# A transposed block moved from ScalarE to VectorE, value products placed between scores, and a store cut into batches

## The edit

Of every second head (j = 1 and 3) VectorE copies block 2 as well as block 3, in the second small attention alone. Its value products are issued singly: one behind the transposes of block 2 and one behind those of block 3, in heads 2 and 3. The last SwiGLU stores each batch of x as soon as it is summed, on SyncE's queue, and the phase that stored all of x is gone.

```diff
-        on_dve = () if decay else (3,)
+        on_dve = [() if decay else (2, 3) if j % 2 else (3,) for j in range(HG)]
...
                     for j in range(HG):
 
                         k, jt = (0, j - 2) if j >= 2 else (1, j + 2)
+                        if before and j == 2:
+                            pe.wait_ge(v_spread, st.n(1))
                         for blocks, turned in (((0, 1), (0, 1)), ((2,), (2,)), ((3,), (3,))):
                             if now:
                                 scores(st.n(0), st.slot(0, 2), j, blocks)
                             if st.has(k):
                                 transposes(st.n(k), jt, turned)
-                        if before and j >= 2:
-                            if j == 2:
-                                pe.wait_ge(v_spread, st.n(1))
+                            if not decay and before and j >= 2 and blocks[0] >= 2:
+                                product(st.n(1), st.slot(1, 2), st.slot(1, 4), 2 * j - 6 + blocks[0])
+                        if decay and before and j >= 2:
                             for kb in (2 * j - 4, 2 * j - 3):
                                 product(st.n(1), st.slot(1, 2), st.slot(1, 4), kb)
...
-                        if kb in on_dve:
+                        if kb in on_dve[j]:
                             continue
...
-                    for kb in on_dve:
+                    for kb in on_dve[j]:
                         dve.wait_ge(tr_ready, 16 * (n - 1) + 4 * j + kb + 1)
...
+                if out_tiles is not None:
+                    for n in range(1, B + 1):
+                        tiles = slice((n - 1) * TB, n * TB)
+                        sp.wait_ge(out_added, n)
+                        sp.dma_start(out_tiles[:, tiles, :], g.x_all[:, tiles, :]).then_inc(out_stored, 16)
+                    sp.wait_ge(out_stored, 16 * B)
...
-        with Phase(nc, "end") as ph:
-            stored = ph.sem("stored")
-            with nc.Block() as block:
-                @block.sync
-                def _(sp):
-                    sp.dma_start(out.rearrange("(t p) d -> p t d", p=P), g.x_all[:]).then_inc(stored, 16)
-                    sp.wait_ge(stored, 16)
```

More of the change, by code:

```diff
@@ L1942, in _, with integer_swiglu @@
                 rows.finish(pool)
-def integer_swiglu(nc, g, name, packed, w, ahead):
+def integer_swiglu(nc, g, name, packed, w, ahead, out_tiles):
     C = HID // P
@@ L1970, in integer_swiglu @@
                                 "acc_done"))
-        out_ready, out_added = ph.sem("out_ready"), ph.sem("out_added")
+        out_ready, out_added, out_stored = ph.sem("out_ready"), ph.sem("out_added"), ph.sem("out_stored")
         rows = RowStats(ph, g) if first else None
@@ L2719, in build @@
                                         a["ln_gamma"], a["ln_beta"])
-                integer_swiglu(nc, g, "ffn5", a["ffn_w"], w, ahead)
+                integer_swiglu(nc, g, "ffn5", a["ffn_w"], w, ahead, None)
                 linear_attention(nc, g, "lin", ahead)
-            integer_swiglu(nc, g, "ffn7", a["ffn_w"], w, None)
-        with Phase(nc, "end") as ph:
-            stored = ph.sem("stored")
-            with nc.Block() as block:
-                @block.sync
-                def _(sp):
-                    sp.dma_start(out.rearrange("(t p) d -> p t d", p=P), g.x_all[:]).then_inc(stored, 16)
-                    sp.wait_ge(stored, 16)
+            integer_swiglu(nc, g, "ffn7", a["ffn_w"], w, None,
+                           out.rearrange("(t p) d -> p t d", p=P))
 def pack(gate, up, down):
```

## The computation

```python
def _L1_attn_a_ref(x, Wqkv, Wout, Wpos, coeffs):
    ...
    pos_bias = jnp.einsum('ijf,hf->hij', pos_feat, Wpos)
    qkv = jnp.einsum('bsd,ed->bse', x, Wqkv)
    q, k, v = jnp.split(qkv, 3, axis=-1)
    ...
    logits = jnp.einsum('bihd,bjhd->bhij', q, k) * scale + pos_bias[None]
    attn = jax.nn.softmax(logits, axis=-1)
    out = jnp.einsum('bhij,bjhd->bihd', attn, v).reshape(B, S, D)
    return jnp.einsum('bsd,ed->bse', out, Wout)

def _L1_ffn_ref(x, w_gate, w_up, w_down):
    ...
    h = jax.nn.silu(gate) * up
    return jnp.einsum('bsh,dh->bsd', h, wd)

x = x + _L1_ffn_ref(_layernorm(x, axis=-1), L1_ffn_w_gate, L1_ffn_w_up, L1_ffn_w_down)
return x
```

## Baseline

| what | us |
|---|---|
| median of three runs | 3944.79 (3940.9 to 3946.11) |
| profiled execution, span from first to last instruction | 3937.9 |
| stretch 2891.6 to 3427.0, the second small attention: length | 535.40 |
| busy there: TensorE, ScalarE, VectorE | 525.64, 520.70, 447.98 |
| granted TensorE clock there | 0.99 |
| final store, from issue to landing | 8.9 |

### Its profile

How to read it: one execution, slowest core, us unless ns; L and a number is a source line. 1 busy time by engine, 2 the same in 40 slices (tenths; PEclk the granted TensorE clock), 3 DMA queues, 4 the chain that set the end, 5 groups by cost and what they waited for, 6 DMA issues and landing times. The chain is left out here.

```text
span 3937.9 us, 57523 instructions
## 1 busy us (share of the span) xinstructions
PE 3409.9 (87%) x18424; PEld 2101.7 (53%) x18424; DVE 3005.3 (76%) x6990; ACT 2470.1 (63%) x4540; POOL 1247.9 (32%) x990
## 2 busy tenths in 40 slices
PE   6888888787976999999999997879799999968875
PEld 3555555565753555555555554657466666643433
DVE  7999999756875776777777774668778888759994
ACT  4888888645742555556556554457379999852325
POOL 1000000144532665665665664445400000030111
PEclk9999999988996999999999998889899999988877
DMA  4222212113336666666666661134332222210000
GB/s 138 54 46 53 52 34 31 32 45 102 138 133 81 87 88 86 84 87 89 82 88 89 85 86 21 50 111 138 116 107 48 37 40 48 31 36 0 1 1 22
DMA packets 206308, 265.33 MB, mean 67 GB/s; under 512 B 95749, under 2 KB 107334, under 8 KB 205883
## 3 DMA queue, kind: packets, MB, share of 16 engines
q1 hardware_dynamic: 196282, 240.66, 34.6%
q0 software_dynamic: 9728, 20.99, 1.6%
HBM read 102.77 MB, written 57.08 MB: 41 GB/s over the span
## 5 line engine op out<-in xcount | busy, mean ns | idle before, releaser
L1303 DVE TENSOR_REDUCE at_b_top<-ps 128x1 f32<-128x512 f32 x1024 | 661.8, 681 | 344.2 <-PE ps L1034 343.5
L1182 ACT ACTIVATE at_b_e<-ps 128x512 f32<-128x512 f32 x1024 | 581.9, 599 | 476.8 <-PE ps L1046 464.4
L649 ACT ACTIVATE at_a_e<-at_a_logits,at_a_neg_top 128x512 f32<-128x512 f32 x1024 | 656.2, 716 | 120.7 <-DVE at_a_neg_top L709 119.0
L920 POOL TENSOR_TENSOR at_b_e_pair<-at_b_e 128x1024 f32<-128x1024 f32 x252 | 594.3, 2378 | 398.3 <-PE ps L1072 395.6
L569 PE MATMUL ps<-at_a_in_k,at_a_in_q 96*128 96x512 f32 x1024 | 476.2, 490 | 144.4 <-DVE at_a_clipped L677 118.6
L1034 PE MATMUL ps<-at_b_k,at_b_q 96*128 96x512 f32 x1024 | 499.5, 493 | 32.6 <-DMA at_b_k<-at_b_k_hi 25.6
L1046 PE MATMUL ps<-at_b_q,at_b_k 98*128 98x512 f32 x1024 | 424.5, 418 | 16.0 <-ACT at_b_e L1182 14.8
L705 DVE CUSTOM_DVE_ANT_0 at_a_logits<-ps,at_a_in_strip 128x512 f32<-128x512 f32 x512 | 340.7, 689 | 84.0 <-PE ps L569 33.2
L569 PEld LDWEIGHTS ps<-at_a_in_k,at_a_in_q 96*128 96x128 f32 x1024 | 184.5, 190 | 356.9 <-DVE at_a_clipped L677 209.4
L514 POOL COPY at_a_v<-at_a_in_v_all 128x128 f32<-128x128 f32 x64 | 34.8, 549 | 1062.5 <-PE ps L592 1062.5
L677 DVE TENSOR_SCALAR at_a_clipped<-ps 128x512 f32<-128x512 f32 x512 | 352.7, 689 | 20.2 <-PE ps L569 19.1
(11 more groups left out here) (338 smaller groups left out, 6513.1 us busy)
## 6 DMA issues: line engine op xcount, KB each, us to landing
moe_stage<-in_moe_w SPq DMA_DIRECT2D x46, 768.0 KB, 4.2
at_b_q<-at_b_q_hi SPq DMA_DIRECT2D x124, 256.0 KB, 5.7
at_b_k<-at_b_k_hi SPq DMA_DIRECT2D x124, 256.0 KB, 7.3
at_b_q<-at_b_q_lo SPq DMA_DIRECT2D x62, 256.0 KB, 7.6
at_b_k<-at_b_k_lo SPq DMA_DIRECT2D x62, 256.0 KB, 8.0
slot_rows<-empty_slots SPq DMA_DIRECT2D x44, 288.0 KB, 5.4
moe_xg<-slot_rows SPq DMA_DIRECT2D x44, 288.0 KB, 4.5
at_a_in_q<-q_hi SPq DMA_DIRECT2D x128, 64.0 KB
```

Source lines behind the costliest of these rows:

```text
L649: act.activation(e[:, j, qb, :], logits[:, j % 2, qb, :], ACT.Exp, bias=neg_top[:, j % 2, qb:qb + 1]).then_inc(exp_done, 1)
L920: pool.tensor_tensor(e_pair[:, j, :, :], e[r][:, j, 0:2, :], e[r][:, j, 2:4, :], ALU.add).then_inc(pair_done, 1)
L1182: act.activation(e[r][:, j, b, :], g.ps[:, shifted_bank(n, b), :], ACT.Exp).then_inc(exp_done, 1)
L1303: dve.tensor_reduce(top[:, t, j, qb:qb + 1], g.ps[:, bank, :], AX_X, ALU.max).then_inc(max_done, 1)
```

## Timing with the edit

The kernel now needs 0.99% more time.

The changed kernel takes 3982.28 us (3978.77 to 3983.4) against 3945.03 us of the kernel before (four runs of each): ratio 1.0099, 95% interval 1.0086 to 1.0113. It is 37 us slower.

The account below looks back on a forecast made before the run. TensorE and VectorE were taken to set the second small attention's pace by turns, not ScalarE. 1.1 to 1.4 us a group, about +40 us, less 5 us for the store, gave 3978 us, range 3940 to 3994.

Parts of the forecast that it names:

- ScalarE doesn't set the pace: Second small attention: ScalarE idles only 8.3 us in 400, waiting for VectorE's maxima; taking two of twelve copies gains nothing.
- The copy added in a light head: Second small attention, head without value products: VectorE doesn't idle there, so the head grows by 0.6 us.
- The copy added in a product head: Head with value products: copy and earlier product use up VectorE's 1.21 us idle time and overrun by 0.3 us.
- TensorE's own work in a product head stays: Second small attention, heads with value products: issuing the products singly leaves TensorE's own work in the head unchanged.
- The other product head: Head with value products, then VectorE's copy and finish: they use up 0.70 us of idle time and overrun by 0.2.
- The sum: Second small attention: 0.6 + 0.2 + 0.3 = 1.1 to 1.4 us a group, 32 times, about +40 us.
- The store: Kernel's end: x leaves batch by batch, only 256 KB remain after the last sum; an estimated 5 us saved.

Follow-up runs that it names:

- the placement alone: The changed kernel with VectorE copying block 3 alone again, value products still single, store batchwise: 3958.88 us, ratio 1.0043 to the kernel before.

## Looking back

### Why the prediction was right

It forecast 3978 us (3940 to 3994) and a slower kernel; measured were 3982.28 us. The main cause is that the attention change put work on TensorE and VectorE, which set the pace by turns, and took it from ScalarE, which didn't: a group of four heads went from 16.7 to 18.15 us, the layer's logits from 531.9 to 577.2 us. Below, a light head is one of the two without value products, a product head one of the two with them; the bias addition and row maximum on VectorE are the logits.

- **ScalarE doesn't set the pace, though it was busy in 391 of 400 us.** Right. What counted was that its little idle time (8.3 us) was waiting for VectorE's maxima. After the change it waited 62.1 us for them. With one copy of twelve taken from it at a place where VectorE had time, the kernel took 3936.21 us; with the batchwise store alone, the attention as before, it took 3934.42.
- **The copy added in a light head costs its 0.6 us.** Right. There VectorE works without idle time: 3.52 us before, 4.11 after. With the extra copies and the store, and the products in pairs as before, the kernel took 3955.99 us, 21.6 more than with the store alone.
- **The copy added in a product head would fit into VectorE's idle time of 1.21 us, but one product ahead of the fourth scores makes VectorE about 0.9 us later, and the two together overrun by 0.3 us.** The mechanism is right, its size was too small. With products in pairs the copy shortened the idle time to 0.62 us and the head stayed at 4.82 us. With products singly as well, the fourth logits came 3.30 us behind the head's first in place of 2.12, so 1.18 us later and not 0.9, and the head took 5.32 us, an overrun of 0.5. With the products single but the copies as before, TensorE ended the same head at 5.14 us; the last 0.18 us are VectorE's.
- **TensorE's own work in a product head stays.** This step failed. From the third scores of a product head to the next head's first, TensorE took 3.40 us with a pair of products, 3.72 with two single ones, and 3.42 with the pair moved ahead of the fourth scores. So two bursts in place of one (a burst is a run of products with nothing else between them) cost it 0.3 us in each of two heads. The same 0.3 us is what the 0.9 us of the step above lacks: the fourth scores wait for the product and for what its burst costs beside it. With the single products and the copies as before, VectorE still idled 0.35 us after the second product head, which TensorE therefore ended, at 5.14 us in place of 4.82. That kernel took 3958.88 us, 24.5 us more than with the store alone.
- **The other product head, behind which VectorE has one copy and the finish (the division by the row sums), overruns by 0.2 us.** It measured 0.4 us (4.81 to 5.21 us). VectorE's next logits started 0.79 us behind the scores there, and 0.67 us where VectorE waits for them, so its path ended about 0.1 us behind TensorE's longer one: by these times either would have cost most of the 0.4 us.
- **The sum.** The three terms named (0.6, 0.2, 0.3) add up to 1.1 us a group, 35 us in 32 groups; the forecast went by 1.1 to 1.4 and 40 us, and no term stood behind the difference. Measured were 0.6 + 0.4 + 0.5 = 1.5 us, and the layer grew by 45.3 us. The store was worth 7.5 us (11.2 to 3.7 us from the start of the last sum to the end), and the kernel with it alone ran 8.8 us faster, in place of 5. That the total came within 4.3 us is partly luck: the margin above the named terms covered half of what they missed, and the store missed on the other side.

Of the store, the Trainium skill (DMA: Bandwidth & Descriptors, Anatomy of one DMA) fits a DMA of GpSimd's path with about 2.0 us fixed and the bytes at 436 GB/s beside it. These stores are SyncE's; by that fit the last 256 KB would take an estimated 2.6 us and the 2 MB of before 6.8 us. The traces have 2.3 and 8.9 us from issue to landing: near for the short store, 2.1 us more for the long one, and the measured ones decide.

The two parts of the attention change add up almost: the logits' stretch grew by 22.9 us with the placement alone, by 19.0 with the copies alone, and by 45.5 with both, each against the store alone. The rest, 3.6 us, is of the size of what VectorE adds to the second product head with both: in the group shown it took 5.32 us, against 5.14 us with the single products alone and 4.83 us with the copies alone.

### What to carry to other kernels

Before work is moved off the busiest engine, look at what ends the idle time of each: an engine 98% busy whose few idle stretches wait for another is carried along, and relief turns into waiting. Where two engines hand work back and forth, look at each head (or tile) by itself: the same 0.6 us copy was free where VectorE idled 1.21 us and cost all of itself where it didn't idle. And what stands ahead of the instruction that the other engine waits for is paid by that engine too, even if the sum of the work is the same.

### What the runs showed of the hardware

A product here is four matmuls of the program (eight in the trace) with weights 32 columns wide, between transposes and scores with weights 128 columns wide. From the start of four transposes it is 0.36 us to the scores behind them but 0.53 us to a product; from the start of a single product it is 1.00 us to the scores behind it, from that of a pair 1.85 us, so a product more costs 0.85 us and a burst of products about 0.15 us at its end. Each burst thus costs about 0.17 + 0.15 = 0.32 us beside its work, at a granted clock of 1.00 (the upper level, 2.4 GHz).

The Trainium skill (TensorEngine Tiling (Array Packing), Key Properties) says that "Changing tiling mode (not just tile) drains the TensorE". The traces agree in that the cost comes with the number of bursts and not with their place: 3.40 and 3.42 us with one burst in two places, 3.72 us with two. Whether it is the change of mode or something else about the start and end of a burst, for example the narrow weight loads, is not shown: no run here takes the two apart.
